# Attention with P kept in fp32: head pairs in column tiles in place of hi/lo parts

## The chip, the cores and the metric

One core of one Trainium2 chip runs the whole program. The metric is the device time of one execution in microseconds. In profile rows PE is TensorE (PEld its weight loads), DVE is VectorE, ACT is ScalarE, POOL is GpSimd and SP the queue that issues most DMAs.

## The reference

A gated cross-attention block, 16 batches of 512 tokens, model width 512, 16 heads of 32, then a mixture of 8 experts:

```python
xn  = layernorm(x)
Q, K, V = xn @ w_q.T + b_q, ctx @ w_k.T + b_k, ctx @ w_v.T + b_v      # 16 heads
attn = softmax(Q K^T / sqrt(32));  o = attn @ V
x = x + tanh(g_xattn) * (o @ w_o.T + b_o)
h = layernorm(x); s = softmax(h @ gate_w.T); top 2 of 8 experts per token
x = x + tanh(g_ffn) * sum over its 2 experts of s_e * ((silu(h w1_e) * (h w3_e)) w2_e)
```

## The kernel before, in words

Three stages follow one another, each a block with its own engine programs: `project_qkv` (Q, K, V into DRAM), `attend_and_route` (attention, residual, LayerNorm, routing) and `run_experts`. The change is in the second.

**Precision.** Matmuls in fp32r take one record of 512 columns. Accuracy comes from splitting an operand into a hi part (rounded to fp32r) and a lo part (the rest). Plain fp32 matmuls are used too (gate logits, L1000; v bias, L914).

**Slots.** All engines walk the same list of slots, one per head `h` of batch `b`, each with four steps `kb`, one per block of 128 keys. Batches 0 and 1 are written out, 2 to 15 are a loop of 16 slots (`run`, L523), and 16 slots more drain the pipeline. Each engine's queue is in program order, so a wait blocks all behind it. In a slot:
- TensorE makes smax (L928, queries by keys of head h, for the row maxima), PV of head h-3 (L941 and L942: v by p_hi, v by p_lo; v's 96 columns are its hi part, lo part and ones, whose output is the row sum), then st of head h-2 (L950, keys by queries, with four rows that subtract each query's maximum), and in step 1 the transpose of the maxima of head h-1 (L954).
- VectorE reduces smax to maxima (L760), spreads the turned maxima over four rows of `qst` (L767), makes one of four p_lo (L499 by way of `make_lo`), the lo part of v (L772) and 1/sum in four blocks of [128 x 128] per group of four heads (L782).
- ScalarE takes the exponential of st twice, into p_full (fp32, L692) and p_hi (fp32r, L693), and copies PV out to `staged` (L717).
- GpSimd makes three of four p_lo (L499), adds and normalises the group's output (L647, L651) and its lo part (L655), and sends rows to experts (L669).
- SP stacks each head's three 32-row parts of `staged` into group tiles by DMA (L581) and loads heads of the next batch.

smax and st have two PSUM buffers each, so smax of step kb waits for the reduction of two steps before.

**Beside it**, for the batch before: output projection (L980 to L984, 52 matmuls, through one PSUM tile `work_ps`), residual and LayerNorm (L810 to L834), transposes (L994), gate logits (L1000), routing mask (`route_mask`, L866 to L888, in step (15, 3)), ranks and slots (L897 to L904).

## Time and profile before

| | |
|---|---|
| three runs | 5148.6, 5153.0 (median), 5153.6 us |
| profiled execution, first to last instruction | 5148.3 us |
| granted TensorE clock, mean | 0.932 of 2.4 GHz |
| TensorE / VectorE / ScalarE / GpSimd busy | 4579.8 / 2782.6 / 2098.6 / 1769.8 us |

The profile is of one execution. Windows are stretches of it in microseconds from its start. A group's row has its line, engine, operation, output and inputs with shapes, count, then busy time and mean ns of one, then idle time of the engine just before it and what ended it. The length of a matmul in the record is that of the whole passage through the array; matmuls overlap, so the distance between two starts is what one costs when they follow closely. The profiled execution's own device time is not listed apart from its span.

### The profile page before, as it was taken

The numbers are of one execution on the slowest core, as the hardware profiler recorded it, in microseconds if no ns is written. First come the engines' busy times: TensorE is split into PE (matmuls) and PEld (weight loads), VectorE is DVE, ScalarE is ACT, GpSimd is POOL, SyncE is SP. The second block draws the span as 40 slices with busy tenths as digits, with TensorE's granted clock in tenths as the row PEclk, the third lists the DMA queues.
The fourth block names the chain that finished last, engine by engine and source line by source line (L and its number), as shares of the span: only waits on it lengthen the run. The fifth ranks groups of instructions, "written<-read, shape, count | busy, mean of one in ns | idle before, by whom it ended". The sixth has DMA issues, their size and how long they took to land. (4 is left out here: it accounts for less than half of the span.)

```text
span 5148.3 us, 78092 instructions
## 1 busy us (share of the span) xinstructions
PE 4579.8 (89%) x25610; PEld 3787.7 (74%) x25611; DVE 2782.6 (54%) x4666; ACT 2098.6 (41%) x4112; POOL 1769.8 (34%) x1342
## 2 busy tenths in 40 slices
PE   8999788777777777777767999999999999999999
PEld 7878555555555555555536999999999999999998
DVE  5455498888888888888853232232323223232322
ACT  2222186666666666666632232232323223232322
POOL 0000187666666666666642010020201001020100
PEclk9999898888888888888878999999999999999999
DMA  6666643333333333333314121121311212121111
GB/s 202 214 197 210 185 118 113 115 115 115 115 114 115 115 115 115 115 115 114 97 64 139 33 78 33 33 80 31 86 33 50 61 37 75 35 82 31 30 33 29
DMA packets 277419, 487.14 MB, mean 95 GB/s; under 512 B 52807, under 2 KB 69575, under 8 KB 277320
## 3 DMA queue, kind: packets, MB, share of 16 engines
q1 hardware_dynamic: 234280, 365.08, 24.4%
q0 software_dynamic: 43040, 121.13, 8.9%
q14 instruction: 85, 0.70, 0.1%
q8 instruction: 14, 0.23, 0.0%
HBM read 259.45 MB, written 176.29 MB: 85 GB/s over the span
## 5 line engine op out<-in xcount | busy, mean ns | idle before, releaser
L1339 PE MATMUL up_ps<-xt_hi,up_hi 128*128 128x256 f32 x4416 | 1237.6, 280 | 5.5 <-DVE up_lo L1281 5.5
L1341 PE MATMUL up_ps<-xt_lo,up_hi 128*128 128x256 f32 x4416 | 1233.5, 279 | 0.0
L1340 PE MATMUL up_ps<-xt_hi,up_lo 128*128 128x256 f32 x4416 | 1233.1, 279 | 0.0
L499 POOL TENSOR_TENSOR p_lo<-p_full,p_hi 128x512 fp32r<-128x512 f32 x768 | 997.9, 1312 | 574.6 <-ACT p_hi L693 572.2
L692 ACT ACTIVATE p_full<-st_ps 128x512 f32<-128x512 f32 x1024 | 620.1, 606 | 718.1 <-PE st_ps L950 714.4
L1179 POOL DMA_INDIRECT out_dram<-y,id_u x138 | 214.2, 1553 | 2029.4 <-DVE y L1290 1990.6
L928 PE MATMUL smax_ps<-kst,qst 96*128 96x512 f32 x1024 | 514.9, 504 | 367.8 <-DVE m_cols L760 364.3
L1300 DVE TENSOR_TENSOR h_raw<-gated_half,up_ps 128x256 f32<-128x256 f32 x552 | 232.4, 421 | 1122.6 <-ACT gated_half L1240 1122.4
L1339 PEld LDWEIGHTS up_ps<-xt_hi,up_hi 128*128 128x128 f32 x4416 | 829.9, 188 | 9.1 <-issue 5.9
L1341 PEld LDWEIGHTS up_ps<-xt_lo,up_hi 128*128 128x128 f32 x4416 | 831.2, 188 | 0.0
L1340 PEld LDWEIGHTS up_ps<-xt_hi,up_lo 128*128 128x128 f32 x4416 | 827.2, 187 | 3.2
L760 DVE TENSOR_REDUCE m_cols<-smax_ps 128x1 f32<-128x512 f32 x1024 | 684.1, 679 | 237.8 <-PE smax_ps L928 163.3
L928 PEld LDWEIGHTS smax_ps<-kst,qst 96*128 96x128 f32 x1024 | 220.9, 216 | 576.5 <-DVE m_cols L760 509.9
L693 ACT ACTIVATE p_hi<-st_ps 128x512 fp32r<-128x512 f32 x1024 | 619.2, 605 | 0.0
L1240 ACT ACTIVATE gated_half<-up_ps 128x256 f32<-128x256 f32 x552 | 211.5, 383 | 946.8 <-PE up_ps L1341 945.7
L941 PE MATMUL pv_ps<-p_hi,v 128*128 128x512 f32 x1024 | 460.9, 450 | 18.8 <-POOL p_lo L499 9.4
L950 PE MATMUL st_ps<-qst,kst 100*128 100x512 f32 x1024 | 453.0, 442 | 8.4 <-ACT p_hi L693 6.7
L942 PE MATMUL pv_ps<-p_lo,v 128*128 128x512 f32 x1024 | 448.5, 438 | 0.0
L1353 PE MATMUL down_ps<-down_hi,h_hi 128*128 128x512 f32 x1104 | 441.1, 400 | 0.0
L1355 PE MATMUL down_ps<-down_lo,h_hi 128*128 128x512 f32 x1104 | 435.2, 394 | 0.0
L1354 PE MATMUL down_ps<-down_hi,h_lo 128*128 128x512 f32 x1104 | 435.1, 394 | 0.0
L1240 ACT ACT_TABLE_LOAD x69 | 88.5, 1283 | 775.1 <-PE up_ps L1341 775.0
(179 smaller groups left out, 7105.8 us busy)
## 6 DMA issues: line engine op xcount, KB each, us to landing
xg<-rows SPq DMA_DIRECT2D x70, 512.0 KB, 4.0
qst<-q_parts SPq DMA_DIRECT2D x128, 256.0 KB, 3.6
kst<-k_parts SPq DMA_DIRECT2D x128, 256.0 KB, 3.4
up_raw<-in_w_dram POOLq DMA_DIRECT2D x32, 1024.0 KB, 8.9
ctx_raw<-in_ctx_t_dram SPq DMA_DIRECT2D x16, 1024.0 KB, 6.7
x_tok<-in_x_dram SPq DMA_DIRECT2D x16, 1024.0 KB, 9.4
k_parts<-kst_hi SPq DMA_DIRECT2D x64, 256.0 KB, 6.2
k_parts<-kst_lo SPq DMA_DIRECT2D x64, 256.0 KB, 5.6
```

Source lines behind the costliest of these rows:

```text
L499: eng.tensor_tensor(p_lo[:, kb, :], p_full[:, kb, :], f32(p_hi[:, kb, :]), ALU.subtract).then_inc(p_lo_dve if kb in DVE_LO else p_lo_pool, 1)
L692: act.activation(p_full[:, kb, :], st_ps[:, kb % 2, :], ACT.Exp, scale=SCALE)
L693: act.activation(p_hi[:, kb, :], st_ps[:, kb % 2, :], ACT.Exp, scale=SCALE).then_inc(exp_done, 1)
L760: dve.tensor_reduce(m_cols[:, h % 2, kb:kb + 1], smax_ps[:, kb % 2, :], AX_X, ALU.max).then_inc(max_done, 1)
L928: pe.matmul(smax_ps[:, kb % 2, :], qst[0:SK, h, blk], kst[0:SK, h, :], start=True, stop=True).then_inc(smax_done, 1)
L941: pe.matmul(pv_ps[:, hy % 2, :], v_head, p_hi[:, kb, :], start=(kb == 0), stop=False)
L942: last = pe.matmul(pv_ps[:, hy % 2, :], v_head, p_lo[:, kb, :], start=False, stop=(kb == KB - 1))
L950: pe.matmul(st_ps[:, kb % 2, :], kst[0:SK + KB, hw, blk], qst[0:SK + KB, hw, :], start=True, stop=True).then_inc(st_done, 1)
L1339: pe.matmul(out, up_hi[:, w, k, cols], xt_hi[:, k, :], start=(k == 0), stop=False)
L1340: pe.matmul(out, up_lo[:, w, k, cols], xt_hi[:, k, :], start=False, stop=False)
L1341: last = pe.matmul(out, up_hi[:, w, k, cols], xt_lo[:, k, :], start=False, stop=(k == KT - 1))
L1353: pe.matmul(down_ps[:, t, :], h_hi[:, m, tok], down_hi[:, m, :], start=(m == 0), stop=False)
```

## The change

- ScalarE takes one exponential per step, in fp32, into `p_exp`, which holds two pairs of heads. p_hi, p_lo and p_full are gone, and so are the hi and lo parts of v: `v_ones` has 32 columns of v and 32 of ones per head, in fp32, filled by GpSimd.
- PV is made for a pair of heads at a time in plain fp32, 64 output columns each, the first head on PSUM partitions 0 to 63, the second on 64 to 127, in one bank. Half of a pair's products (two key blocks) is issued at the end of a slot, the other half at the end of the next.
- One [128 x 512] copy per pair goes to `staged`; three DMAs per pair instead of six. The sums go into a [16 x 128] block per group, one reciprocal per group; 1/sum is written to DRAM and read back, broadcast over 32 partitions per head.
- The maxima are turned by four transposes of one column each into one row, which ScalarE copies, negated, into one row of `qst`.
- `work_ps` gets a second buffer: projections and transposes alternate, and their waits are one step looser.

The diff at its core:

```diff
-        v_sb = [sb(f"v_{i}", [P, KB, HALF * VW + P - VW], F32R) for i in range(2)]
+        v_ones = [sb(f"v_ones_{i}", [P, KB, HALF, 2 * HD]) for i in range(2)]
         m_cols = sb("m_cols", [P, 2, KB])
-        p_full = sb("p_full", [P, KB, S])
-        p_hi = sb("p_hi", [P, KB, S], F32R)
-        p_lo = sb("p_lo", [P, KB, S], F32R)
-        staged = sb("staged", [VW, 2, S])
-        o_by_hi = sb("o_by_hi", [P, S])
-        o_by_lo = sb("o_by_lo", [P, S])
-        sums = sb("sums", [P, 2, S])
-        recip = sb("recip", [P, S])
+        p_exp = sb("p_exp", [P, 2, 2, KB, S])
+        staged = sb("staged", [P, 2, S])
+        o_pack = sb("o_pack", [P, 2, S])
+        sums = sb("sums", [GH * TT, 2, P])
+        recip = sb("recip", [GH * TT, 2, P])
+        recip_rows = sb("recip_rows", [P, 2, S])
...
+                def stack_pair():
+                    i = (h - 5) % H // 2
+                    n = (h - 5) // GH
+                    part, w = n % 2, i % 2
+                    if w == 0:
+                        at_least(sp, o_norm_ready, NG * b + n - 1)
                         sp.sem_inc(group_begun, 1)
-                    sp.wait_ge(o_staged, z + 1)
-                    for part, dst in enumerate((o_by_hi[:], o_by_lo[:], sums[:, (h // GH + 1) % 2, :])):
-                        sp.dma_start(dst[HD * j:HD * j + HD, :], staged[HD * part:HD * part + HD, h % 2, :]).then_inc(stacked[h % 2], 16)
-                if head_exists(b, h - 4) and h % GH != 0:
-                    stack_head()
-                if head_exists(b, h - 4) and h % GH == 0:
-                    stack_head()
+                    sp.wait_ge(o_staged, pairs_before(b, h - 5) + 1)
+                    for t in range(2):
+                        sp.dma_start(o_pack[HD * (2 * w + t):HD * (2 * w + t) + HD, part, :],
+                                     staged[2 * HD * t:2 * HD * t + HD, w, :]).then_inc(o_stacked[w], 16)
+                    sp.dma_start(sums[2 * TT * w:2 * TT * w + 2 * TT, part, :], staged[HD:P:2 * HD, w, :]).then_inc(sums_stacked[w], 16)
...
+                def spread_recip():
+                    n = h // GH - 2
+                    part = n % 2
+                    sp.wait_ge(recip_done, NG * b + n + 1)
+                    sp.dma_start(recip_dram[part], recip[:, part, :]).then_inc(recip_saved[part], 16)
+                    sp.wait_ge(recip_saved[part], 16 * groups_of_parity(b, n))
+                    src = recip_dram[part].rearrange("(j c) q -> j (c q)", j=GH).unsqueeze(1).to_broadcast([GH, HD, S])
+                    sp.dma_start(recip_rows[:, part, :], src).then_inc(recip_spread[part], 16)
...
+                if h in (1, 6) and not tail:
+                    i = h // 6
+                    pool.wait_ge(v_loaded, 16 * (2 * b + i + 1))
+                    at_least(pool, pair_done, PAIRS * b - PAIRS // 2 * (1 - i))
+                    pool.sem_inc(v_begun, 1)
+                    pool.tensor_copy(v_ones[i][:, :, :, 0:HD], v_in[:].rearrange("p k (h c) -> p k h c", c=HD)).then_inc(v_ready[i], 1)
...
-                            pool.tensor_tensor(o_t[:], o_by_hi[:], o_by_lo[:], ALU.add).then_inc(o_summed, 1)
-                        if h % GH == 1 and kb == 3:
-                            pool.wait_ge(recip_done, KB * (G + 1))
-                            pool.wait_ge(o_summed, G + 1)
-                            pool.tensor_tensor(o_t[:], o_t[:], recip[:], ALU.mult).then_inc(o_norm_ready, 1)
+                            pool.tensor_tensor(o_t[:], o_pack[:, part, :], recip_rows[:, part, :], ALU.mult).then_inc(o_norm_ready, 1)
...
-                        act.activation(p_full[:, kb, :], st_ps[:, kb % 2, :], ACT.Exp, scale=SCALE)
-                        act.activation(p_hi[:, kb, :], st_ps[:, kb % 2, :], ACT.Exp, scale=SCALE).then_inc(exp_done, 1)
-                    if kb == 1:
-                        if h in (1, 5) and not tail:
-                            i = h // 4
-                            act.wait_ge(v_loaded, 16 * (2 * b + i + 1))
-                            at_least(act, p_used, KB * (H * b - HALF * (1 - i)))
-                            act.activation(v_part(i, 0), v_in[:].rearrange("p k (h c) -> p k h c", c=HD), ACT.Copy).then_inc(v_hi_ready, 1)
+                        if kb == 0 and h % 2 == 0:
+                            at_least(act, pair_done, pairs_before(b, h - 2) - 1)
+                        act.activation(p_exp[:, (h - 2) // 2 % 2, h % 2, kb, :], st_ps[:, kb % 2, :], ACT.Exp,
+                                       scale=SCALE).then_inc(exp_done, 1)
+                    if kb == 0 and h % 2 == 1 and head_exists(b, h - 5):
+                        i = (h - 5) % H // 2
+                        act.wait_ge(pair_done, pairs_before(b, h - 5) + 1)
+                        at_least(act, o_stacked[i % 2], 32 * (NG * b + (h - 5) // GH))
+                        at_least(act, sums_stacked[i % 2], 16 * (NG * b + (h - 5) // GH))
+                        act.activation(staged[:, i % 2, :], pv_ps[:], ACT.Copy).then_inc(o_staged, 1)
+                    if kb == 2 and head_exists(b, h - 1):
+                        act.wait_ge(m_turned, u)
+                        act.activation(qst[SK:SK + 1, (h - 1) % H, :], turn_ps[0:1, :], ACT.Copy, scale=-1.0).then_inc(m_row_ready, 1)
...
-                    if kb == 1 and head_exists(b, h - 1):
-                        dve.wait_ge(m_turned, u)
-                        maxima = turn_ps[0:KB, 0:P].unsqueeze(1).to_broadcast([KB, KB, P])
-                        own = cst[0:KB, 0:KB].unsqueeze(2).to_broadcast([KB, KB, P])
-                        rows_m = qst[SK:SK + KB, (h - 1) % H, :].rearrange("r (c q) -> r c q", q=P)
-                        dve.scalar_tensor_tensor(rows_m, maxima, -1.0, own, ALU.mult, ALU.mult).then_inc(m_row_ready, 1)
-                    if not tail and h in (1, 5) and kb == 2:
-                        i = h // 4
-                        dve.wait_ge(v_hi_ready, 2 * b + i + 1)
-                        dve.tensor_tensor(v_part(i, 1), v_in[:].rearrange("p k (h c) -> p k h c", c=HD), f32(v_part(i, 0)), ALU.subtract).then_inc(v_lo_ready, 1)
-                    if h % GH in (0, 1) and kb in (0, 1) and group_exists(b, h // GH - 2):
-                        G = NG * b + h // GH - 2
-                        part = 2 * (h % GH) + kb
-                        if part == 0:
-                            dve.wait_ge(stacked[0], 96 * (G + 1))
-                            dve.wait_ge(stacked[1], 96 * (G + 1))
-                            at_least(dve, o_norm_ready, G)
-                        blk = slice(part * P, part * P + P)
-                        dve.reciprocal(recip[:, blk], sums[:, (h // GH) % 2, blk]).then_inc(recip_done, 1)
-                    if (kb - 1) % KB in DVE_LO and head_exists(b, h - 2 - (kb == 0)):
-                        make_lo(dve, H * b + h - 2 - (kb == 0), (kb - 1) % KB)
...
-                    if head_exists(b, h - 3):
-                        hy, y = (h - 3) % H, u - 3
-                        half, hv = hy // HALF, hy % HALF
-                        if kb == 0:
-                            if hy == 0:
-                                pe.wait_ge(v_lo_ready, 2 * b + 1)
-                            if hy == HALF:
-                                pe.wait_ge(v_lo_ready, 2 * b + 2)
-                            at_least(pe, o_staged, y - 1)
-                        wait_lo(pe, y, kb)
-                        v_head = v_sb[half][:, kb, hv * VW:hv * VW + P]
-                        pe.matmul(pv_ps[:, hy % 2, :], v_head, p_hi[:, kb, :], start=(kb == 0), stop=False)
-                        last = pe.matmul(pv_ps[:, hy % 2, :], v_head, p_lo[:, kb, :], start=False, stop=(kb == KB - 1))
-                        last.then_inc(p_used, 1)
                     if head_exists(b, h - 2):
                         hw, w = (h - 2) % H, u - 2
                         if kb == 0:
                             pe.wait_ge(m_row_ready, w + 1)
                         at_least(pe, exp_done, KB * w + kb - 1)
-                        pe.matmul(st_ps[:, kb % 2, :], kst[0:SK + KB, hw, blk], qst[0:SK + KB, hw, :], start=True, stop=True).then_inc(st_done, 1)
+                        pe.matmul(st_ps[:, kb % 2, :], kst[0:SK + 1, hw, blk], qst[0:SK + 1, hw, :], start=True, stop=True).then_inc(st_done, 1)
                     if kb == 1 and head_exists(b, h - 1):
                         pe.wait_ge(max_done, KB * u)
                         at_least(pe, m_row_ready, u - 1)
-                        pe.transpose(turn_ps[0:KB, 0:P], m_cols[:, (h - 1) % 2, :], ident).then_inc(m_turned, 1)
+                        for c in range(KB):
+                            last = pe.transpose(turn_ps[0:1, c * P:c * P + P], m_cols[:, (h - 1) % 2, c:c + 1], ident)
+                        last.then_inc(m_turned, 1)
+                    if kb == 3 and h % 2 == 1 and head_exists(b, h - 3):
+                        pair_values(b, h, h - 3, 0)
+                    if kb == 3 and h % 2 == 0 and head_exists(b, h - 4):
+                        pair_values(b, h, h - 4, 2)
...
+            def pair_values(b, h, h0, kb0):
+                i = h0 % H // 2
+                half, hv = divmod(2 * i, HALF)
+                par = h0 // 2 % 2
+                if kb0 == 0:
+                    at_least(pe, o_staged, pairs_before(b, h0))
+                    if hv == 0:
+                        pe.wait_ge(v_ready[half], b + 1)
+                pe.wait_ge(exp_done, KB * (H * b + h0 + 1) + kb0 + 2)
+                for kb in range(kb0, kb0 + 2):
+                    for t in range(2):
+                        last = pe.matmul(pv_ps[2 * HD * t:2 * HD * t + 2 * HD, :], v_ones[half][:, kb, hv + t, :],
+                                         p_exp[:, par, t, kb, :], start=(kb == 0), stop=(kb == KB - 1))
+                if kb0:
+                    last.then_inc(pair_done, 1)
...
-                elif g == 0:
-                    pe.wait_ge(x1_ready, TT * (b - 1) + t)
+                elif g == 0 and t >= 2:
+                    pe.wait_ge(x1_ready, TT * (b - 1) + t - 1)
                 if t == 0:
                     pe.wait_ge(ot_lo_ready, NG * (b - 1) + g + 1)
+                out = work_two[:, t % 2, :]
...
```

## Rows read from the trace of the kernel before

**Rows 1.** Windows by stage: length, busy us (instructions) per engine, granted clock, DMA share, GB/s.
```profile
624.86:710.00 85.14, 69.82 (x246) 44.22 (x246) 75.67 (x106) 65.47 (x129) 61.81 (x48) 0.88 0.49 133
710.00:827.20 117.20, 95.48 (x360) 64.74 (x360) 103.50 (x154) 82.43 (x160) 86.00 (x65) 0.90 0.41 119
827.20:2629.90 1802.70, 1398.71 (x5181) 948.97 (x5181) 1523.40 (x2282) 1131.24 (x2172) 1236.13 (x967) 0.85 0.38 112
2629.90:2711.90 82.00, 36.36 (x135) 21.74 (x135) 27.02 (x69) 10.52 (x20) 28.23 (x27) 0.67 0.20 73
2711.90:5148.30 2436.40, 2398.17 (x17120) 2243.97 (x17120) 748.71 (x1526) 649.91 (x1417) 327.77 (x211) 0.99 0.22 52
```

**Rows 2.** Groups of instructions in one steady batch, 1341.2 to 1470.9, the costliest.
```profile
L499 POOL TENSOR_TENSOR p_lo<-p_full,p_hi 128x512 fp32r<-128x512 f32 x48 | 62.6, 1315 | 37.1 <-ACT p_hi L693 37.0
L760 DVE TENSOR_REDUCE m_cols<-smax_ps 128x1 f32<-128x512 f32 x64 | 42.8, 679 | 15.8 <-PE smax_ps L928 10.2 <-issue 5.2
L692 ACT ACTIVATE p_full<-st_ps 128x512 f32<-128x512 f32 x64 | 38.6, 603 | 48.9 <-PE st_ps L950 48.6
...
L499 DVE TENSOR_TENSOR p_lo<-p_full,p_hi 128x512 fp32r<-128x512 f32 x16 | 17.7, 1108 | 0.4 <-ACT p_hi L693 0.4
L782 DVE RECIPROCAL recip<-sums 128x128 f32<-128x128 f32 x16 | 15.2, 948 | 0.4
...
L928 PEld LDWEIGHTS smax_ps<-kst,qst 96*128 96x128 f32 x64 | 14.2, 222 | 36.8 <-DVE m_cols L760 33.1 <-issue 1.5
L767 DVE SCALAR_TENSOR_TENSOR qst<-turn_ps,cst 4x512 fp32r<-4x512 f32 x16 | 10.9, 684 | 2.3 <-PE turn_ps L954 1.6
...
L772 DVE TENSOR_TENSOR v<-v_in,v 128x1024 fp32r<-128x1024 f32 x2 | 6.0, 2980 | 0.0
...
L1000 PE MATMUL work_ps<-wo_raw,gw 128*8 128x512 f32 x8 | 4.1, 594 | 0.0
```

**Rows 3.** Waits in the same batch: who waited for whom, us in total, times, longest.
```profile
PE smax_ps L928 <- DVE m_cols L760: 23.3, 8, 11.6
DVE m_cols L760 <- PE smax_ps L928: 10.2, 16, 1.2
```

**Rows 4.** Vector engine in time, end of a batch: routing mask, then the next batch.
```profile
1467.74 0.97 DVE L874 TENSOR_TENSOR rt<-rt,r 128x32 f32<-128x32 f32 x1
...
1470.78 0.17 DVE L888 TENSOR_SCALAR tok_id<-tok_id 128x4 f32<-128x4 f32 x1
1476.05 0.69 DVE L760 TENSOR_REDUCE m_cols<-smax_ps 128x1 f32<-128x512 f32 x1 [5.09 <-issue]
```

**Rows 5.** Vector engine in time, the tail: first and last of the 19 mask instructions.
```profile
2692.07 0.19 DVE L866 TENSOR_REDUCE r<-rt 128x4 f32<-128x32 f32 x1 [0.29 <-ACT rt L711]
...
2695.89 0.17 DVE L888 TENSOR_SCALAR tok_id<-tok_id 128x4 f32<-128x4 f32 x1
```

**Rows 6.** TensorE in time: two fp32r matmuls; one plain fp32 product and the next.
```profile
1448.16 0.39 PE L942 MATMUL pv_ps<-p_lo,v 128*128 128x512 f32 x1
1448.39 0.39 PE L950 MATMUL st_ps<-qst,kst 100*128 100x512 f32 x1
...
1449.77 1.02 PE L1000 MATMUL work_ps<-wo_raw,gw 128*8 128x512 f32 x2
1450.72 0.50 PE L928 MATMUL smax_ps<-kst,qst 96*128 96x512 f32 x1
```

**Rows 7.** TensorE in time: eight 128-column transposes, and what follows.
```profile
2766.38 1.03 PE L1323 MATMUL turn_m_ps<-ident_m,xg 128*128 128x128 f32 x8
2767.17 0.48 PE L1353 MATMUL down_ps<-down_hi,h_hi 128*128 128x512 f32 x1
```

**Rows 8.** Windows after a batch ends: TensorE idle, then restarted.
```profile
1471.00:1476.70 5.70, 0.00 (x0) 0.00 (x0) 0.66 (x2) 0.00 (x0) 0.00 (x0) 0.50 0.35 88
1476.70:1486.50 9.80, 9.71 (x35) 6.88 (x36) 8.85 (x14) 5.34 (x10) 2.98 (x3) 0.50 0.08 20
```

**Rows 9.** DMA issues of the same batch: count, KB each, us to landing.
```profile
sums<-staged SPq DMA_DIRECT2D x16, 64.0 KB, 2.0
```

More of the change, by code:

```diff
@@ L325, in _, with attend_and_route @@
                 batch(b)
-def attend_and_route(nc, x, q_parts, k_parts, v_raw, wo_t, bv, bo, gates, gate_w_t, consts, x1_rows, rows, counts,
-                     heads=HEADS):
+def attend_and_route(nc, x, q_parts, k_parts, v_raw, recip_dram, wo_t, bv, bo, gates, gate_w_t, consts, x1_rows,
+                     rows, counts, heads=HEADS):
     B, S, D = x.shape
@@ L487, in past_first, with pairs_before, groups_of_parity, group_stacked @@
             return not isinstance(b, int) or b >= 2
-        def wait_lo(eng, w, kb):
-            if kb in DVE_LO:
-                eng.wait_ge(p_lo_dve, len(DVE_LO) * w + DVE_LO.index(kb) + 1)
-            else:
-                others = [k for k in range(KB) if k not in DVE_LO]
-                eng.wait_ge(p_lo_pool, len(others) * w + others.index(kb) + 1)
-        def make_lo(eng, w, kb):
-            eng.wait_ge(exp_done, KB * w + kb + 1)
-            eng.tensor_tensor(p_lo[:, kb, :], p_full[:, kb, :], f32(p_hi[:, kb, :]), ALU.subtract).then_inc(
-                p_lo_dve if kb in DVE_LO else p_lo_pool, 1)
-        def v_part(i, part):
-            return v_sb[i][:, :, 0:HALF * VW].rearrange("p k (h c) -> p k h c", c=VW)[:, :, :, part * HD:part * HD + HD]
+        def pairs_before(b, h):
+            return PAIRS * b + h // 2
+        def groups_of_parity(b, n):
+            return (NG // 2) * b + n // 2 + 1
+        def group_stacked(eng, stacked, each, G):
+            for w in range(2):
+                eng.wait_ge(stacked[w], each * (G + 1))
         def group_exists(b, n):
@@ L809, in residual @@
                     dve.wait_ge(x_res_loaded, 16 * b)
[L810 removed]
+                dve.scalar_tensor_tensor(x1[:, t, :], work_two[:, t % 2, :], gate[:, 0:1], x_res[:, t, :], ALU.mult, ALU.add).then_inc(x1_ready, 1)
                 dve.wait_ge(x1_ready, n)
```

87 lines of the change are left out of this document (44 added, 43 removed).

## The prediction

> **What bounds the kernel now.** I read the busy time by stage first [rows 1]. The expert stage takes 2436.4 us, with TensorE at full clock and busy nearly throughout; the change does not touch it, nor the projections before 624.86. The whole change lies in attention: 85.1 us for batch 0 (no projection of a batch before beside it), 117.2 for batch 1, 1802.7 for the 14 batches of the loop (128.8 each) and an 82.0 us tail.
>
> In a batch no engine is full, but VectorE comes nearest: 1523.4 / 14 = 108.8 us of 128.8, or 84%. The groups of one batch (129.7 us, 16 heads) stand in [rows 2] and its waits in [rows 3]: TensorE sat 23.3 us in front of smax, each time for a reduction by VectorE, and half of that is one stall of 11.6 us. The reader should see that smax leads everything: scores, exponentials and PV are queued behind it. [rows 4] shows that stall's cause: VectorE does the routing mask, then starts nothing for 5.09 us where the loop jumps back, then reduces again. In the tail, with GpSimd idle, the same 19 mask instructions take 4.0 us [rows 5]; in the loop some take 0.97 instead of 0.19 [rows 4], while GpSimd works. Batch 0 agrees: it is all but full of VectorE (75.7 of 85.1 us).
>
> So VectorE's queue sets the order now, and the question is what TensorE costs once VectorE has been relieved.
>
> **What is taken from VectorE, ScalarE and GpSimd.** Per batch VectorE loses p_lo (17.7), the max rows (10.9), the v residuals (6.0) and 12 of 16 reciprocal blocks: one [16 x 128] block per group is left, 4 x 0.95 = 3.8 instead of 15.2 [rows 2]. What remains is 108.8 - 17.7 - 10.9 - 6.0 - 11.4 = 62.8 us. ScalarE loses 64 exponentials (38.6) and gains 16 max-row copies of 512 elements, by the same row some 0.6 each, 9.6. GpSimd loses 48 p_lo (62.6) and 4 sums and gains two v copies of 1024 elements: no row has one; below they cannot cost nothing, above two of its 512-element operations, 2 x 1.3 each, 5.3 in all. I take the upper end and it changes nothing, as GpSimd is far from full. ScalarE and GpSimd had no more than 1131.2 / 14 = 80.8 and 1236.1 / 14 = 88.3 us per batch [rows 1] and shrink too, so none of the three sets a batch of 95 us or more. What this brings is the end of TensorE's waiting, nothing beyond.
>
> **TensorE's own time, per slot (one head), full clock.** The distance between starts counts, not the busy column: 0.23 for an fp32r matmul [rows 6] (starts at 1448.16 and 1448.39).
> - 4 smax and 4 st: 8 x 0.23 = 1.84, as before. One row of m instead of four in st is free: columns set the time.
> - Transposes: 4 instead of 1, each 0.79 / 8 = 0.10 [rows 7]: 0.40.
> - PV: before, 8 fp32r matmuls, 1.84. After, each slot has 4 plain fp32 products (two key blocks of two heads), 64 output columns, 512 moving. The nearest row is in [rows 6]: the gate product is one instruction of the program and two in the record (x2), 1.02 long for both; its first takes to 1450.72 - 1449.77 = 0.95 until the next work. A single record of it is 0.59 long [rows 2], so the second starts 0.43 after the first. It has only 8 output columns, so a narrow product is not cheaper: alone, 4 products take 8 x 0.43 = 3.44. The two heads use disjoint halves of the array and of the PSUM partitions. Overlapped without loss they take 4 x 0.43 = 1.72. Matmuls start in program order, and each product's two records hit the same half: the second record of head A and the first of head B can run together, the next pair too, so 5 x 0.43 = 2.15. No row has two matmuls side by side. I take 2.15, since nothing but queue order ties the halves, and keep 1.72 and 3.44.
> - Changing between whole and halved array, twice a slot: a matmul is 0.40 long at a 0.23 distance [rows 6], so draining costs at most 0.17, together 0.34; below, nothing.
>
> Slot: 1.84 + 0.40 + 2.15 + 0.34 = 4.73; 16 slots 75.7. Other TensorE work per batch: 52 projection matmuls x 0.23 = 12.0, 16 transposes 1.6, four gate products x 0.95 = 3.8, small ones some 1.4: 18.8. Sum 94.5.
>
> The Trainium skill (page TensorEngine Tiling (Array Packing), section Key Properties) says that different tiles run matmuls in parallel and that changing the tiling mode drains TensorE. By the first, 1.72 would be the slot's PV, which is rival 1 below; by the second, the 0.34 is really paid. No row of this trace has a column tile, so none confirms either.
>
> **What still waits.** Per slot ScalarE's new copies stand between exponentials; the staging copy (0.6, every other slot) can hold st by a quarter of a microsecond: 0.15 x 16 = 2.4. The mask: from smax 3, VectorE needs 0.9 to end its reduction (0.17 of draining and 0.68), 4.0 for the mask (GpSimd now quiet), 5.1 for the jump and 0.7 for the next reduction: 10.7. TensorE meanwhile has st 0.23, PV with its changes 2.49, and two smax, two st and the transposes of the next head 1.32: 4.0. It idles 6.7. After such a stall it ran 9.8 us at 0.50 of its clock, 1.2 instead of 2.4 GHz [rows 8]: 4.9 lost. LayerNorm and slots still block VectorE; their excess over the 2.0 us that it has free in each slot is some 2. The projection's waits for the residual go, as two buffers alternate, and are not in TensorE's sum.
>
> Batch: 94.5 + 2.4 + 6.7 + 4.9 + 2 = 110.5, against 128.8: -18.3, times 14 = -256. Batch 1 lacks the jump: 96.9, 1.6 idle, 3 for a shorter slow stretch and 2 make 103.5, -14. Batch 0: 75.7 less what its first heads lack (2 x 0.92 and 3 x 2.49), 66.4, with 2 for ScalarE and 7 for half clock at the start: 75, -10. Tail: three reciprocals fewer (-2.9), two more landings as 1/sum goes out and returns (2 x 2.0, [rows 9]), and a residual chain shorter by about 1: 0. Total -280: 5148.3 becomes 4868. The median of the runs shown, 5153.0, is 4.7 above this execution's span, so **4873**.
>
> SP now waits for recip_done and for the landing of the saved rows (2.0) once per group. Behind it stand the next pair's stacking and the loads of q and k for the next batch, which have about a batch of time. GpSimd's product waits for the broadcast rows, more than a slot ahead of ot_hi. The v copy has two slots until PV needs it, and the exponentials' wait for pair_done asks for a pair two slots old; both cost nothing while slots keep their order. If SP's cover is gone, a slot grows by 2.0 per group, 8 per batch, 112 in the loop.
>
> **Rivals.**
> 1. The halves overlap without loss: PV 1.72, 15 paid slots x 0.43 = 6.5 per batch (one lies in the mask's cover), -105 in all: **4768**. For it: nothing is shared. Against: program order.
> 2. TensorE's clock stays at the 0.85 mean of the loop [rows 1] although it idles less: 94.5 / 0.85 = 111.2, plus 2.4, 6.7 and 2, is 122.3; -6.5 x 14, -5 and -5: **5052**. For it: each stall is followed by a long slow stretch [rows 8].
> 3. No overlap: the fp32 products queue up, PV 3.44. A slot gains 1.29, a batch 15 x 1.29 = 19.4: 129.9, +15; batch 1 +5, batch 0 +7: 5180 with the median's offset. Without any drain 5.1 per batch less, 5098. Middle **5140**: the change moves VectorE's load onto TensorE and comes out even.
> 4. Slower: no overlap, and the loads of the narrow weights are not hidden either. A load of 128 columns takes 0.22 [rows 2]; at 0.11 for 64 columns 8 loads add 0.9, and 15 x 0.9 x 16 = 216: **5396**. It decides from a PV of 3.7 per slot, changes included (2.49 + 18.3 / 15). Against: at a 0.23 distance between matmuls [rows 6] a load of 0.22 lies under the matmul before.
>
> **Chances.** Staggered overlap 0.42, full 0.13, slow clock 0.12, none 0.20, slower still 0.13. The likeliest's own range is 4700 to 5000. The 8-in-10 range goes from 4700 (full overlap and no drain) to 5180 (no overlap). About 0.2%, 10 us, is what a measurement can tell from no change. Faster: the first three, 0.67, and 0.08 of the fourth; same 0.05 and slower 0.07 of it, with the fifth 0.20.
>
> **What the profile would show.** Right: pv matmuls starting in pairs at disjoint halves, with 2.1 us between the first and the end of a slot's eight; granted clock over 0.9 in the loop; VectorE under 65 us per batch and waiting for smax; one stall of 6 to 7 us. Wrong: eight pv records at 0.43 distance, or load gaps between them; smax waiting for reductions as often as now; st waiting for the max row from ScalarE; SP late with the rows.

## The result, and the profile after

The changed kernel takes **4687.5 us** (median of 4 runs, 4683.5 to 4693.0) where the kernel before takes 5150.9 beside it: a ratio of 0.910 (0.9086 to 0.9111), 463 us less. The forecast was 4873, the range 4700 to 5180. The sign was right; the gain was two thirds again as large as forecast, and the time lies just below the range. It is nearest to rival 1, 4768.

The profiled execution is 4683.5 us long. First the stages, which answer to [rows 1]; columns as there.

```profile
621.90:695.00 73.10, 69.14 (x289) 33.46 (x289) 44.58 (x69) 44.40 (x80) 8.18 (x7) 0.95 0.56 149
695.00:790.20 95.20, 92.10 (x410) 47.03 (x408) 57.24 (x109) 55.20 (x99) 13.16 (x11) 1.00 0.47 133
790.20:2172.30 1382.10, 1317.23 (x5858) 666.56 (x5860) 826.04 (x1638) 763.34 (x1361) 296.50 (x265) 0.98 0.47 136
2172.30:2230.90 58.60, 29.73 (x132) 17.89 (x129) 16.02 (x51) 7.53 (x14) 13.98 (x13) 0.76 0.19 69
```

The loop fell from 1802.7 to 1382.1, **98.7 us per batch** instead of 128.8 (forecast 110.5), at a clock of 0.98 instead of 0.85. Batches 0 and 1 fell from 202.3 to 168.3 together (-34, forecast -24), the rest by 10: attention's tail by 23 and the start by 3, of which 16 are lost again before the expert stage's first transposes (forecast 0). TensorE, in the loop busy for 94.1 us of 98.7, is now nearly full. The expert stage is unchanged: 2414.3 us from its first transposes to the end in both.

The groups of one batch, answering to [rows 2], and the waits of TensorE, answering to [rows 3]:

```profile
L768 DVE TENSOR_REDUCE m_cols<-smax_ps 128x1 f32<-128x512 f32 x64 | 42.5, 684 | 37.8 <-PE smax_ps L918 37.0 <-issue 0.4
L703 ACT ACTIVATE p_exp<-st_ps 128x512 f32<-128x512 f32 x64 | 37.4, 598 | 41.9 <-PE st_ps L925 41.4
L961 PE MATMUL pv_ps<-p_exp,v_ones 128*64 128x512 f32 x128 | 32.7, 634 | 0.0
...
L714 ACT ACTIVATE qst<-turn_ps 1x512 fp32r<-1x512 f32 x16 | 9.3, 584 | 0.4
...
L654 POOL COPY v_ones<-v_in 128x1024 f32<-128x1024 f32 x2 | 2.1, 1042 | 0.0
...
L824 DVE TENSOR_SCALAR xr<-x_res,small 128x512 f32<-128x512 f32 x4 | 2.0, 540 | 0.6 <-POOL small L669 0.6
```

```profile
PE smax_ps L918 <- DVE m_cols L768: 3.3, 2, 2.8
PE work_ps L981 <- POOL ot_lo L666: 1.0, 1, 1.0
```

VectorE now waits 37.0 us for smax where it waited 10.2, and TensorE waits for it 3.3 instead of 23.3. One slot of TensorE in time, answering to [rows 6]:

```profile
1305.47 0.43 PE L918 MATMUL smax_ps<-kst,qst 96*128 96x512 f32 x1
1305.74 0.39 PE L925 MATMUL st_ps<-qst,kst 97*128 97x512 f32 x1
1306.06 1.94 PE L961 MATMUL pv_ps<-p_exp,v_ones 128*64 128x512 f32 x8
1307.93 0.50 PE L918 MATMUL smax_ps<-kst,qst 96*128 96x512 f32 x1
1308.26 0.40 PE L925 MATMUL st_ps<-qst,kst 97*128 97x512 f32 x1
```

The row x8 holds four products of two records each. They take 1307.93 - 1306.06 = **1.87 us**, against 2.15 forecast. The single records behind this row start at 1306.060 and .067, .540 and .546, .969 and .976, 1307.399 and .405: four pairs, 7 ns apart inside a pair and some 0.43 between pairs. The changes between whole and halved array show in the distances around it: 0.32 instead of 0.23 ahead (1305.74 to 1306.06) and 0.33 instead of 0.23 behind (1307.93 to 1308.26), 0.19 together, inside the forecast's bound of 0.34. PV with its changes is 1.87 + 0.19 = 2.06 per slot, not 2.49.

The end of a batch, answering to [rows 4]: VectorE in time, then TensorE, then windows of the restart, answering to [rows 8].

```profile
1185.50 0.17 DVE L878 TENSOR_SCALAR tok_id<-tok_id 128x4 f32<-128x4 f32 x1
1186.08 1.29 DVE L768 TENSOR_REDUCE m_cols<-smax_ps 128x1 f32<-128x512 f32 x2 [0.41 <-issue]
```

```profile
1186.83 0.80 PE L918 MATMUL smax_ps<-kst,qst 96*128 96x512 f32 x1 [2.76 <-DVE m_cols L768]
```

```profile
1186.80:1192.40 5.60, 5.57 (x12) 1.93 (x12) 2.56 (x4) 1.78 (x3) 0.00 (x0) 0.50 0.46 108
1192.40:1202.40 10.00, 9.97 (x58) 4.98 (x57) 7.10 (x16) 6.68 (x12) 2.59 (x3) 0.98 0.43 138
```

The jump costs VectorE 0.41 us, not 5.09. TensorE idles 2.76 instead of 11.6 (forecast 6.7), and is at half clock for 5.6 us instead of 9.8, so 2.8 lost instead of 4.9. The slow stretch does not follow every time: one batch later the stall is 2.77 us, and the whole batch runs at full clock.

```profile
1284.89:1382.44 97.55, 92.27 (x418) 47.04 (x418) 58.67 (x117) 54.25 (x97) 21.23 (x19) 1.00 0.48 141
```

Over the loop TensorE's busy time is 94.1 per batch against 92.3 in this one, so the slow clock costs 1.8 on average. The page's queues agree on what went at the jump: packets that fetch instructions,

```profile
q14 instruction: 85, 0.70, 0.1%
```

in the kernel before, 17 after. Before, they come in every pass of the loop, and the 6 us after the jump at 1341.0 hold three; after, the loop has five in its first pass and none in the other 13.

A new wait of TensorE, for `ot_lo` (the low part of a group's output, which GpSimd makes for the output projection), in time:

```profile
1209.38 0.48 SPq L586 DMA_DIRECT2D recip_dram<-recip  x1
1213.89 0.62 SPq L589 DMA_DIRECT2D recip_rows<-recip_dram  x1
1219.64 1.27 POOL L662 TENSOR_TENSOR o_t<-o_pack,recip_rows 128x512 f32<-128x512 f32 x1 [13.77 <-DMA o_pack<-staged]
1220.94 0.63 ACT L720 ACTIVATE ot_hi<-o_t 128x512 fp32r<-128x512 f32 x1 [1.18 <-POOL o_t L662]
1222.07 1.05 POOL L654 COPY v_ones<-v_in 128x1024 f32<-128x1024 f32 x1
1224.31 1.27 POOL L666 TENSOR_TENSOR ot_lo<-o_t,ot_hi 128x512 fp32r<-128x512 f32 x1
1225.63 0.50 PE L981 MATMUL work_ps<-wo_hi,ot_hi 128*128 128x512 f32 x1 [0.98 <-POOL ot_lo L666]
```

SP sends 1/sum out at 1209.38 and can fetch it back only at 1213.89: the 8 KB took 4.5 us to land. GpSimd's product starts late (its row names a stacking, but that of its own group was issued at 1203.86), ScalarE stands 1.18 for it, and before `ot_lo` GpSimd sends rows and copies v. Then TensorE stands 0.98. Which of these delays counts is not shown, as no run changes one alone.

### The profile page after: what moved, and what is told of

It is laid out like the page before. It is cut to its first block, busy times and chain, and to the rows that moved or that the text cites. A ratio compares the mean times of both kernels' runs of the same rounds, so it can differ in the third digit from the quotient of the medians.

```text
span 4683.5 us, 76050 instructions
## 1 busy us (share of the span) xinstructions
PE 4486.8 (96%) x26378; PEld 3472.8 (74%) x26379; DVE 1995.0 (43%) x3930; ACT 1679.4 (36%) x3184; POOL 696.5 (15%) x542
## 4 chain that ended last, share of the span: by engine, by line
PE 51%; DMA 0%; DVE 0%; issue 0%; SPq 0%; ACT 0%; POOL 0%; ACTq 0%; POOLq 0%; DVEq 0%
PE up_ps L1338 11%; PE up_ps L1340 11%; PE up_ps L1339 11%; PE down_ps L1352 6%; PE down_ps L1354 6%; PE down_ps L1353 5%; PE turn_m_ps L1322 1%; DMA rows<-pad 0%; DMA xg<-rows 0%; DMA ident_m<-in_ident_dram 0%; POOL out_dram L1178 0%; DVE up_lo L1280 0%; ACT L1220 0%; ACT up_hi L1220 0%; SPq L1141 0%
## 5 line engine op out<-in xcount | busy, mean ns | idle before, releaser
L703 ACT ACTIVATE p_exp<-st_ps 128x512 f32<-128x512 f32 x1024 | 597.3, 598 | 633.8 <-PE st_ps L925 626.0
L961 PE MATMUL pv_ps<-p_exp,v_ones 128*64 128x512 f32 x2048 | 513.6, 624 | 1.1 <-POOL v_ones L654 1.1
L918 PE MATMUL smax_ps<-kst,qst 96*128 96x512 f32 x1024 | 464.4, 454 | 49.3 <-DVE m_cols L768 49.1
L925 PE MATMUL st_ps<-qst,kst 97*128 97x512 f32 x1024 | 416.0, 407 | 3.2 <-ACT p_exp L703 1.8
L918 PEld LDWEIGHTS smax_ps<-kst,qst 96*128 96x128 f32 x1024 | 195.1, 191 | 296.2 <-DVE m_cols L768 177.9
L1289 DVE TENSOR_SCALAR y<-down_ps,id_weight 128x512 f32<-128x512 f32 x140 | 104.3, 750 | 505.7 <-PE down_ps L1354 505.7
L961 PEld LDWEIGHTS pv_ps<-p_exp,v_ones 128*64 128x64 f32 x2048 | 127.4, 139 | 245.2 <-issue 234.2
L1294 DVE TENSOR_TENSOR h_lo<-h_raw,h_hi 128x256 fp32r<-128x256 f32 x552 | 276.9, 502 | 11.4 <-ACT h_hi L1234 0.4
```

What stands on the lines that cost most here:

```text
L703: act.activation(p_exp[:, (h - 2) // 2 % 2, h % 2, kb, :], st_ps[:, kb % 2, :], ACT.Exp, scale=SCALE).then_inc(exp_done, 1)
L918: pe.matmul(smax_ps[:, kb % 2, :], qst[0:SK, h, blk], kst[0:SK, h, :], start=True, stop=True).then_inc(smax_done, 1)
L925: pe.matmul(st_ps[:, kb % 2, :], kst[0:SK + 1, hw, blk], qst[0:SK + 1, hw, :], start=True, stop=True).then_inc(st_done, 1)
L961: last = pe.matmul(pv_ps[2 * HD * t:2 * HD * t + 2 * HD, :], v_ones[half][:, kb, hv + t, :], p_exp[:, par, t, kb, :], start=(kb == 0), sto ...
```

## The experiments

Where attention's values are altered, tokens are routed differently and the expert stage has 68 or 69 tiles instead of 70. It is then 69 or 35 us shorter (2345.1 and 2379.0 instead of 2414.3), which I add back and call "corrected". All other differences are in attention. Batches are measured between two passes of the loop.

### PV: do the halves overlap?

**x1_whole**, the second half given up:

```diff
-last = pe.matmul(pv_ps[2 * HD * t:2 * HD * t + 2 * HD, :], v_ones[half][:, kb, hv + t, :],
+last = pe.matmul(pv_ps[:], v_ones[half][:, kb, hv:hv + 2, :],
                  p_exp[:, par, t, kb, :], ...)
```

> The changed kernel, but each PV product has all 128 output columns (both heads' v) and writes the whole tile; count, moving data and issue order of the products stay. What it leaves out: the products add up across the two heads, so PV is a mixture. If the column tiles are what halves PV, four products now take 8 x 0.43 = 3.44 us in place of 1.87, a batch of the loop grows by about 1.5 x 15 = 22 us to some 121, and the time goes to about 4687 + 16 x 22 = 5040. If two records would run side by side in any case (theory B: the pairing is only how the record shows one fp32 product), it stays within 10 us of 4687.

4903.1 (0.9515, 0.9499 to 0.9531), corrected **4972**: 285 more than the changed kernel. A batch is 116.1, 17.4 more: TensorE's busy time rises by 20 through PV, whose records now start singly, 0.43 apart, and its waits shrink.

```profile
1303.87 3.60 PE L961 MATMUL pv_ps<-p_exp,v_ones 128*128 128x512 f32 x8
1306.91 0.80 PE L918 MATMUL smax_ps<-kst,qst 96*128 96x512 f32 x1
1307.54 0.39 PE L925 MATMUL st_ps<-qst,kst 97*128 97x512 f32 x1
```

Eight times 0.43 is 3.44: smax may start only when its turn comes and runs long (0.80), st starts 3.67 after PV. So the column tiles are worth 285 us. Even without them the kernel would be 179 us faster than before: rival 3's place, at 4972 rather than 5140. As the whole array stays whole here, the forecast to compare with is rival 3 without draining, 5098. That the 0.09 and 0.10 at the changes belong to the column tiles shows here too: most starts from st to PV are 0.23 to 0.24 apart, and 3.44 and one distance of 0.23 make the 3.67.

**x2_head_outer** asks whether program order ties the halves (head A twice, then head B twice, instead of alternating):

```diff
-for kb in range(kb0, kb0 + 2):
-    for t in range(2):
+for t in range(2):
+    for kb in range(kb0, kb0 + 2):
```

> The changed kernel with the four PV products of a slot issued as A, A, B, B (head outermost) in place of A, B, A, B. If matmuls start in program order, only the middle of the row can overlap: 7 steps of 0.43 = 3.0 us in place of 1.87, a batch grows by 16 to 18 us and the time goes to about 4960. If TensorE (or the build) reorders freely between the two halves, PV stays at 1.9 and the time within 10 us of 4687.

4683.0 (0.9087, 0.9066 to 0.9108), the same; the row is the same too, and the records again form four pairs, now 13 ns apart.

```profile
1295.88 1.94 PE L961 MATMUL pv_ps<-p_exp,v_ones 128*64 128x512 f32 x8
1297.75 0.50 PE L918 MATMUL smax_ps<-kst,qst 96*128 96x512 f32 x1
```

**x9_less_b** drops one of head B's two products per slot:

```diff
-for t in range(2):
+for t in range(2 - kb % 2):
```

> The changed kernel without half of the second head's PV products (key blocks 1 and 3), so per slot three products in place of four; left out is that half of the second head's sum. If the second head's products run wholly beside the first head's, the first head alone still takes 2 x 0.86 = 1.72 us: the time stays within 10 us of 4687 and the record shows two pairs and two single matmuls, 0.43 apart. If the two records that start together belong to one product, a slot loses 0.43 and a batch 6.5: about 4590.

4624.2, corrected 4693, the same as with all four. Six records take as long as eight (1298.32 - 1296.45 = 1.87):

```profile
1296.45 1.93 PE L961 MATMUL pv_ps<-p_exp,v_ones 128*64 128x512 f32 x6
1298.32 0.50 PE L918 MATMUL smax_ps<-kst,qst 96*128 96x512 f32 x1
```

So the second head's products run wholly beside the first's, whatever their order: the 5 x 0.43 of the forecast was wrong. The Trainium skill (page TensorEngine Tiling (Array Packing), section Key Properties) says that different tiles load and multiply in parallel; the four pairs agree.

### The jump: is it the length of the code?

**x3_more_code** adds 64 tiny operations to VectorE's batch (four of 8 columns per slot), **x4_same_time** 16 longer ones (of 128 columns), **x3d_code192** 192 tiny ones.

```diff
+for n in range(3):                                   # x3d_code192; once in x3_more_code
+    dve.memset(idle[:, 3 * (KB * h + kb) + n, :], 0.0)
```

> The changed kernel with 64 tiny VectorE memsets (8 columns each) in the loop body, one per step: VectorE's loop has 283 instructions in place of 219 (269 in the kernel before). Theory code: the 5.1 us that VectorE stood at the loop's jump before, and 0.4 in the changed kernel, depends on how long its loop is; then the stall comes back and costs 4 to 5 us and a slow stretch per batch, 4687 + 14 x 6 = about 4770. Theory other (the stall went because GpSimd or the DMA queues are quieter): no stall, and at most 16 x 1 us from busier VectorE, 4690 to 4705.

> The control to the run with 64 tiny memsets: 16 memsets of 128 columns per batch, 235 instructions in VectorE's loop, about as much added VectorE time. Theory code: no stall at the jump, 4687 to 4700. If the cost of the other run is VectorE's busy time and not the length of its loop, both runs lose alike.

> The changed kernel with 192 tiny VectorE memsets (4 columns) in the loop body: with 64 the stall at the jump had not come back and the code queue had moved 19 packets against 85 of the kernel before and 17 of the changed one. Theory code: past some length of code the engine must fetch it anew in each pass; then the code queue shows packets in every batch again, VectorE stands for about 5 us at the jump and the time goes to 4760 or more. If the stall was nothing to do with code: no packets, and up to 12 us of VectorE time per batch hidden or not, 4690 to 4740.

x3_more_code 4690.2 (0.9105) and x4_same_time 4692.1 (0.9117): no change, jump 0.3, 19 and 17 fetch packets. x3d_code192 4765.1 (0.925, 0.9232 to 0.9269): 78 us slower, 88 packets, and the stall is back at 13 jumps, 5.3 us each. Its added VectorE time is no rival: it is 3 us per batch, and the 2 us of x4_same_time cost 5 us in all.

```profile
DVE idle L765 <- issue: 68.8, 13, 6.1
```

So the 5 us at the jump come with instruction fetching, and this with longer code. Where the limit lies stays open: VectorE issues 291 recorded instructions per batch in the kernel before, which stalls, and 306 in x3_more_code, which doesn't. Its own number of instructions can't be the whole rule.

### VectorE's share

**x8_before_relief** is the kernel before with VectorE relieved of its p_lo and of three of four reciprocals. The product that read this p_lo reads p_hi once more, so TensorE's work stays.

```diff
-if (kb - 1) % KB in DVE_LO and head_exists(b, h - 2 - (kb == 0)):
-    make_lo(dve, H * b + h - 2 - (kb == 0), (kb - 1) % KB)
```

> The kernel before with VectorE relieved and TensorE's work kept: VectorE makes no p_lo (its block's second matmul takes p_hi again), and one reciprocal block of [128 x 128] per group instead of four, used for all four; a redundant wait is gone too. Left out: one lo part of four, and three quarters of the reciprocals. Theory A (VectorE's queue set the batch): VectorE loses 29 of 108.8 us; TensorE's sum at full clock is 79 us, so a batch falls from 128.8 to 95 to 105 and the time to 4700 to 4820. Theory B (the gain came from TensorE's own instructions, or from ScalarE's and GpSimd's): less than 5 us per batch, over 5070.

4956.7 (0.9621, 0.9605 to 0.9637), corrected **5026**: only 125 less than before, and this includes the stall at the jump, which went too (VectorE issues 244 instructions per batch here). In x3d_code192 such a stall cost 78, so the relief itself may be worth as little as 47, an estimate from these two runs. VectorE's queue was not the whole of it. TensorE still waits 19.7 us per batch for reductions, although VectorE has 32 us to spare.

**x5_old_max_row** is the changed kernel with the max row of before (one transpose, VectorE writes four rows in place of ScalarE's one):

```diff
-for c in range(KB):
-    last = pe.transpose(turn_ps[0:1, c * P:c * P + P], m_cols[:, (h - 1) % 2, c:c + 1], ident)
+pe.transpose(turn_ps[0:KB, 0:P], m_cols[:, (h - 1) % 2, :], ident).then_inc(m_turned, 1)
```

> The changed kernel with the old max-row path: one transpose of four columns and one VectorE instruction that writes four masked rows, in place of four transposes and a copy by ScalarE. TensorE is 95% busy in a batch of the changed kernel; three transposes of 0.11 us less per head are 5.2 us per batch, and VectorE has room for 16 x 0.68. Theory A (TensorE sets the batch): 4687 - 16 x 5 = about 4610. Theory B (the new path is what helped, because VectorE's queue is still in the way of smax): 4690 to 4780.

4672.0 (0.9073, 0.9058 to 0.9088): 15 less, though the two intervals just touch. The new max-row path is at best no gain. Of some 0.3 us of transposes saved per slot, 4.8 per batch, 1 arrives. VectorE's four-row writes delay its reductions again (TensorE waits 4.7 us per batch for them, in 3 waits, instead of 3.3), which is 1.4 of the missing 3.8; the rest is not shown.

### GpSimd: the chain, or its company?

I had costed GpSimd's relief at nothing. **x10_before_no_lo** takes GpSimd's p_lo out of x8_before_relief as well (both PV products read p_hi, so TensorE's work is unchanged); **x11_before_one_exp** takes out the second exponential besides.

```diff
-if head_exists(b, h - 2) and kb not in DVE_LO:
-    make_lo(pool, H * b + h - 2, kb)
...
-act.activation(p_full[:, kb, :], st_ps[:, kb % 2, :], ACT.Exp, scale=SCALE)     # x11 alone
```

> The kernel before with VectorE relieved, as in the run that showed 119.9 us per loop batch, and now GpSimd's low parts of p are gone too: both PV products of a key block read the high part, and wait for the exponential only. TensorE's own work and ScalarE's double exponentials are the same. (Left out: the low parts of p, the reciprocals of three of four blocks.) Theory A, that the kernel before lost its time in the chain exponential, low part on GpSimd (1.3 us each, 48 per batch), PV, next scores: the batch falls to 105 to 110 us, 140 to 200 us less in the loop than 4957 with the same correction. Theory B, that ScalarE's double exponentials (80 us of 120, with waits for TensorE between) or TensorE's own order set it: the batch stays at 117 to 120. Theory C, GpSimd's port traffic slows VectorE: VectorE's busy time per batch, 88, falls to under 80 too.

> The run before this one with the second exponential of each block gone as well (64 x 0.6 = 38.6 us of ScalarE per batch); TensorE's work is again the same. (Left out besides: the full-precision copy of p.) If the exponentials' chain sets the order after GpSimd's part is gone, the batch falls by a further 5 to 12 us, to 97 to 105, near the changed kernel's 98.7. If it was GpSimd's chain alone, this one equals the run before within 2 us per batch.

x10_before_no_lo: 4741.0 (0.9201, 0.9187 to 0.9216), corrected **4776**: 250 less than 5026, a batch of 104.1. x11_before_one_exp: 4689.9 (0.9103, 0.9089 to 0.9117), corrected 4725: 51 less, a batch of 100.8. In this order of removal the largest piece of the whole gain is GpSimd's. **z1_lo_unused** asks why: x10_before_no_lo, with GpSimd doing the same 48 subtractions per batch on buffers of its own, which nobody reads.

```diff
+pool.wait_ge(exp_done, KB * (H * b + h - 2) + kb + 1)
+pool.wait_ge(idle_done, 3 * (H * b + h - 2) + kb + 1)
+pool.tensor_tensor(idle[:, 0, :], idle[:, 1, :], idle[:, 2, :], ALU.subtract).then_inc(idle_done, 1)
```

> The run without low parts of p (4741; 104 us per batch), with GpSimd again doing 48 subtractions of 512 elements per batch, each after its exponential as before, but on buffers of its own that nobody reads or waits for. Nothing in TensorE's, VectorE's or ScalarE's program is changed. Theory A (the chain through GpSimd was the price: TensorE waited for low parts): the time stays at 4741 to 4760 and VectorE's busy time at 75 us per batch. Theory B (contention: GpSimd's tensor operations stretch VectorE's, so reductions come late and TensorE's clock falls after each stall): the time goes back by most of the 250 us, 4900 to 4960, VectorE's busy time to 88 and the granted clock below 0.90.

4969.4 (0.9654, 0.964 to 0.9669), corrected 5005: **228 of the 250 us come back, although no one waits for the result.** That leaves 22 for the chain exponential, low part, PV. VectorE's groups, first without and then with the unused subtractions:

```profile
L755 DVE TENSOR_REDUCE m_cols<-smax_ps 128x1 f32<-128x512 f32 x64 | 43.3, 687 | 24.6 <-PE smax_ps L921 23.7 <-issue 0.4
L827 DVE TENSOR_SCALAR xr<-x_res,small 128x512 f32<-128x512 f32 x4 | 3.0, 787 | 0.0
L767 DVE TENSOR_TENSOR v<-v_in,v 128x1024 fp32r<-128x1024 f32 x2 | 2.4, 1220 | 1.3 <-ACT v L697 1.3
```

```profile
L764 DVE TENSOR_REDUCE m_cols<-smax_ps 128x1 f32<-128x512 f32 x64 | 43.4, 686 | 28.8 <-PE smax_ps L930 27.8 <-issue 0.3
L836 DVE TENSOR_SCALAR xr<-x_res,small 128x512 f32<-128x512 f32 x4 | 4.0, 1045 | 0.0
L776 DVE TENSOR_TENSOR v<-v_in,v 128x1024 fp32r<-128x1024 f32 x2 | 3.9, 1934 | 0.8 <-ACT v L706 0.8
```

Reductions out of PSUM keep their 686 ns; operations with two inputs in SBUF, and the copy-like LayerNorm step, stretch. VectorE's busy time rises from 75.6 to 82.8 per batch only. But the stretched ones sit in blocks (mask, LayerNorm), and the reduction behind a block is late:

```profile
PE smax_ps L930 <- DVE m_cols L764: 13.8, 6, 6.6
...
PE work_ps L984 <- POOL ot_lo L659: 3.2, 1, 3.2
...
PE smax_ps L930 <- ACT p_hi L699: 1.9, 1, 1.9
```

A batch of 104.9 became one of 117.0. TensorE's waits explain it: +4.9 for reductions (13.8 against 8.9), +3.2 for GpSimd's own late ot_lo, +1.9 behind an exponential, and +2.2 of busy time at a lower clock (0.91 against 0.93), 12.2 in all. This is one of the mildest batches: the loop's mean is 119.0 against 104.1, and most others wait 4.7 to 4.8 for ot_lo and are busy for 96 to 98. So "company" is two things, slower and later VectorE work, and GpSimd's own queue.

**z2_after_pool_load** lays the same 48 subtractions on the changed kernel.

> The changed kernel with the same 48 unused subtractions on GpSimd per batch. GpSimd then has 21 + 63 = 84 us of 98.7. Theory B (contention): VectorE's busy time rises from 59.6 to some 70 us, the mask from 4 to some 8 us, the stall at the mask from 2.8 to 6, with a longer slow-clock stretch: 5 to 10 us per batch, 4760 to 4830. Theory A (no contention worth the name): 4687 to 4700, as GpSimd's own duties (o_t, ot_lo, v copies) have slots of slack.

4878.5 (0.9476, 0.9462 to 0.9491): **191 us slower** than the changed kernel, more than either theory said; the batch whose groups follow is 111.4.

```profile
1136.81:1248.17 111.36, 98.70 (x418) 49.08 (x418) 64.91 (x118) 54.60 (x97) 82.42 (x67) 0.93 0.41 124
```

```profile
PE smax_ps L927 <- DVE m_cols L777: 7.1, 4, 4.8
PEld work_ps L990 <- POOL ot_lo L671: 5.7, 1, 5.7
...
PE work_ps L990 <- POOL ot_lo L671: 5.3, 1, 5.3
```

Against the changed kernel's batch: +3.8 for reductions, +4.3 for ot_lo, which queues behind the unused work, and +3.9 busy at the lower clock. So a third is later reductions, a third GpSimd's own queue, and a third the clock, which both kinds of wait may lower. GpSimd had been costly in both ways, far below full.

The Trainium skill (page SBUF — State Buffer, section SBUF: two separate sides) says that VectorE and GpSimd share one pair of ports, held by one instruction at a time, which concerns VectorE's operations with two inputs in SBUF or in a two-port mode. The rows agree: 1220 to 1934 ns for the v residual, 687 and 686 for the reductions out of PSUM.

### Better versions

The changed kernel's one stall is the mask. **y1_mask_parts** cuts it into six parts behind six reductions (four at the end of the batch, two in the next), with the gate products in four consecutive key blocks. **y2_parts_later** also moves the output projection and all behind it one key block later. **y4_parts_old_row_only** is y1_mask_parts with the old max row, **y3_parts_old_row** has all three.

```diff
-LOGITS_AT = [divmod(52 + 2 * k, KB) for k in range(KT)]
-TAKE_LOGITS_AT, TURN_LOGITS_AT, SCORES_AT, EXP_AT, MASK_AT = [divmod(59 + n, KB) for n in range(5)]
+LOGITS_AT = [divmod(52 + k, KB) for k in range(KT)]            # y2: 53
+TAKE_LOGITS_AT, TURN_LOGITS_AT, SCORES_AT, EXP_AT = [divmod(56 + n, KB) for n in range(4)]   # y2: 57
+MASK_AT = [divmod(n, KB) for n in range(60, 64)]               # y2: 61, and three parts in the next batch
+MASK_NEXT = [divmod(n, KB) for n in range(2)]
```

> The changed kernel with its routing mask no longer in one block of 19 instructions (4 us) after the last reduction of a batch, but in six parts of 3 to 5, one behind each of four reductions at the end of the batch and two at the start of the next; the gate's four products stand in four key blocks in a row instead of every other. Theory A: the stall of 2.8 us in front of smax and the slow-clock stretch behind it (5.6 us at half speed, 2.8) vanish: 5 us per batch, 75 us in all, 4610. Theory B: the parts each delay a reduction by 0.6 and smax waits for it in small pieces, half is given back: 4650. Theory C: nothing gained or lost, 4687.

> The mask in parts as in the run before; besides, the output projection and all behind it one key block later, so that GpSimd's low part of o is there (1.0 to 1.7 us per batch), and the max row as in the kernel before (one transpose, VectorE writes four rows). Gain over the mask in parts alone: 1.2 x 14 = 17 for the projection and 15 for the max row, 4580 to 4590, if each goes as it did alone. Rival: with parts of the mask and the max row both on VectorE, its reductions come late in more slots, and the time is that of the mask in parts or up to 30 worse.

> The mask in parts (4652) with the max row as in the kernel before, without the later projection. If the max row on VectorE is what cost the last version its 37 us (VectorE is then too full in the key blocks with a part of the mask): 4685. If the later projection cost it: 4637, the 15 us that the old max row gave on the changed kernel.

> The mask in parts with the projection and what is behind it one key block later, max row as in the changed kernel. If the wait for GpSimd's low part of o (1.0 to 1.7 us per batch) really is on the path: 4635. If the later projection pushes the mask further into the next batch and TensorE waits for it at the rank products: 4690.

| | us | ratio to before | loop batch |
|---|---|---|---|
| changed kernel | 4687.5 | 0.9098 (0.9086 to 0.9111) | 98.7 |
| y1_mask_parts | 4652.1 | 0.9030 (0.9018 to 0.9043) | 96.1 |
| **y2_parts_later** | **4637.8** | 0.9007 (0.8995 to 0.9019) | 94.9 |
| y4_parts_old_row_only | 4642.3 | 0.9014 (0.9001 to 0.9026) | 95.2 |
| y3_parts_old_row | 4689.5 | 0.9100 (0.9087 to 0.9112) | 98.0 |

The parts bring 35 us, half of theory A; the longest wait for a reduction in the batch measured fell from 2.8 to 1.0. The later projection brings 14 more, the old max row 10 more (the first interval touches that of y1_mask_parts, the second overlaps it), but both together lose it all: a batch of y3_parts_old_row ran at a clock of 0.95 (98.83 us), the next at 1.00 (97.23), with waits of 1.4 for the logits and 3.3 for reductions. Why the two don't add stays open. The best, y2_parts_later, beats the changed kernel by 50 us:

```profile
1174.99:1269.82 94.83, 92.14 (x422) 47.31 (x418) 57.42 (x118) 54.05 (x97) 21.30 (x19) 1.00 0.49 145
```

## Why the prediction was wrong, step by step

The total missed by 186 us, 165 of them in the 14 loop batches: 98.7 instead of 110.5 each, 11.8 too much.

- **PV 2.15 per slot: failed.** "Each product's two records hit the same half", and matmuls start in program order, was to cost a fifth step. Measured are four steps, 1.87, in either order (x2_head_outer), with the second head free (x9_less_b). With the changes, over-stated at 0.34 (0.19 measured), PV was 2.06 and not 2.49: 15 x 0.43 = 6.5 us per batch, 90 in the loop. This is the largest step that was wrong. Rival 1 had the mechanism, and its slot sum of 1.72 + 0.34 = 2.06 was exact by luck, one term 0.15 too low and the other 0.15 too high; its total of 4768 would still have missed by 80.
- **Idle at the mask 6.7: mis-sized.** The term of 5.1 for the jump was 0.4, as the new loop fetches no code after its first pass (x3d_code192 brings the stall back). Without its 4.7 and with the rest as forecast the idle time is about 2; measured are 2.8: 3.9 less per batch. I had carried the jump over as a fixed cost, though [rows 4] showed it only for this code.
- **Slow clock 4.9: mis-sized**, 2.8 in the batch shown and 1.8 in the mean of the loop; 3.1 less. The stall was shorter, and in some batches no slow stretch followed it; why not stays open. Rival 2 fell: 0.98, not 0.85.
- **What was not in the sum**: a wait for GpSimd's ot_lo, 0.6 to 1.7 us in 13 of the 14 batches and 1.1 on average, where three batches before had 0.4. "Both cost nothing while slots keep their order" and "more than a slot ahead of ot_hi" were wrong here: 1/sum took 4.5 us to land and not 2.0, ScalarE waited for the product, and the v copy stood ahead of ot_lo.
- **The small terms held only as a sum.** With PV mended, TensorE's own work was 94.5 - 6.5 = 88.0, and the waits beside the mask 2.4 + 2, together 92.4. Measured at full clock are 92.3 of busy time and 0.7 of other waits. The 2.4 in front of st shows in no wait; smax and st start further apart than 0.23 in places (0.32 behind PV and behind the transposes). How much of it belongs to which term, the rows don't tell. In all: 6.5 + 3.9 + 3.1 less, 1.1 and 0.6 more, is 11.8.
- **Relief: VectorE 62.8, 59.6 measured; ScalarE's copies 9.6, 9.3; the v copies' own time at most 5.3, 2.1.** These held. Transposes 0.40 per slot: 0.35 from the first to the next smax, and 0.09 more behind it, held.
- **"VectorE's queue sets the order": incomplete.** Of the 463 us, taken off in this order, relieving VectorE gave 125 (with the stall at the jump), GpSimd's subtractions 250, of which 228 by their company and not by their result, the second exponential 51, and the change of PV's form with all the rest 37. It did not spoil the forecast, since this was summed up from TensorE's own work at full clock, whatever delays it. But "What this brings is the end of TensorE's waiting" hid where the waiting came from. [Rows 4] had the clue, 0.97 against 0.19, and I used it for the mask only.
- **No overlap: 5140** was too dear: x1_whole has it, at 4972. It had 129.9 per batch; 116.1 were measured, at full clock and with 2.0 instead of 6.7 us of waiting for reductions.
- **The narrow weights**: loads of 64 columns took 0.14, under the matmuls. Rival 4 fell with that.

Of the signs named ahead, clock over 0.9 and VectorE under 65 us: seen. Products in pairs: seen, but 1.87 and not 2.1. The stall of 6 to 7 us was 2.8. "SP late with the rows", a sign of being wrong, was seen in part, as above.

## What to carry to other kernels

Sum a restructured kernel from the engine that will be full, and question every term carried over from the old code: the stall at a loop's jump belonged to the old code, and much of the slow clock to the stalls. An engine that is far from full can still be the dearest: here 63 us of GpSimd tensor work per batch cost some 14 us (228 over 16 batches) though nobody read its result, so move elementwise fp32 work off it before you tune its consumers. Two independent fp32 products with up to 64 output columns each belong in disjoint column halves; their order hardly matters.

## What the runs showed of the hardware

- Two 64-column fp32 products in disjoint halves cost as much as one: 0.43 per record pair of 512 columns, 1.87 for four products against 3.44 in one tile; entering and leaving the halved array cost 0.09 and 0.10.
- VectorE's operations with two SBUF inputs grew from 0.19 to 0.97 (routing) and from 1.22 to 1.93 (residual) beside GpSimd's subtractions, the LayerNorm step with one such input from 0.79 to 1.05; its reductions out of PSUM didn't (0.686).
- VectorE paused 4.9 to 6.1 us at each jump of its loop in two kernels with 85 and 88 instruction-fetch packets in all, and 0.3 to 0.5 in the changed kernel and x3_more_code with 17 and 19.
- An 8 KB write of 1/sum to DRAM took 1.3 to 5.6 us to land in the changed kernel's loop.
